# Value stage of a recommender tower: weight splits two at a time, output-projection waits pair by pair, another order of the sum banks

## What was changed

The order of the six sum banks swaps the two pairs of projection banks. The eight output-weight splits of tile 0, all placed between `weigh(0, 0)` and `values(0, 2, 0)` before, are placed two at a time behind the four value parts of groups 2 and 3. The first projection products wait for each pair of heads instead of all four pairs at the start; tile 0 keeps the full wait, as its bias product uses `o_acc[1][1]`.

```diff
-    sum_banks = [*pv_acc, *o_acc[0], *o_acc[1]]
+    sum_banks = [*pv_acc, *o_acc[1], *o_acc[0]]
...
             weigh(tile, 0)
-            if tile == 0:
-                late()
             values(tile, 2, 0)
             if tile == 0:
                 beside((2, 0))
+                late(0)
             values(tile, 2, 1)
+            if tile == 0:
+                late(1)
             weigh(tile, 1)
             values(tile, 3, 0)
+            if tile == 0:
+                late(2)
             if not last:
                 split(tile + 1, 0)
             values(tile, 3, 1)
+            if tile == 0:
+                late(3)
             if not last:
                 split(tile + 1, 1)
...
-            def late():
-                for i in range(HEADS):
-                    split_w(i)
+            def late(i):
+                for w in (2 * i, 2 * i + 1):
+                    split_w(w)
...
             def project(tile):
-                pe.wait_ge(oc_lo_out, pair_count(tile, GROUPS - 1, PAIRS - 1))
                 if tile == 0:
+                    pe.wait_ge(oc_lo_out, pair_count(tile, GROUPS - 1, PAIRS - 1))
                     bias()
...
                     for h in range(HEADS):
+                        if j == 0 and h % 2 == 0:
+                            pe.wait_ge(oc_lo_out, pair_count(tile, GROUPS - 1, h // 2))
```

More of the change, by code:

```diff
@@ L863, in heads, with order @@
         return x[:, i * 2:(i + 1) * 2, :].rearrange("p h (n b) -> p h n b", n=N)[:, :, :, g * G:(g + 1) * G]
-    def order(values, weigh, split, project, late=lambda: None, beside=lambda at: None):
+    def order(values, weigh, split, project, late=lambda i: None, beside=lambda at: None):
         for t in range(2):
```

## What the kernel has to compute

```python
vr = heads(sr @ Wv_r.T + bv_r)
vi = heads(si @ Wv_i.T + bv_i)
...
out_r = jnp.einsum('bhnm,bhmd->bhnd', w, vr).transpose(0, 2, 1, 3).reshape(Bsz, N, D)
out_i = jnp.einsum('bhnm,bhmd->bhnd', w, vi).transpose(0, 2, 1, 3).reshape(Bsz, N, D)
attn_r = out_r @ Wo_r.T + bo_r
attn_i = out_i @ Wo_i.T + bo_i
```

## The kernel as it stood

| what | us |
|---|---|
| time, median of 3 runs (3055.49 to 3058.26) | 3055.53 |
| the profiled execution's own time | 3054.33 |
| its span | 3052.4 |
| PE busy in the span | 2958.2 (97%) |
| DVE busy | 1344.3 (44%) |
| ACT busy | 1078.2 (35%) |
| value stage, first `values` product to last `project` product | about 2031.7 to 2490 |
| tile 0: DVE starts the eight `wo_lo` splits | 2049.47 |
| tile 0: end of the softmax on DVE (`soft`, L509) starts | 2059.19 |
| tile 0: input of tile 1, first half, lands and ACT starts its split | 2066.14 |
| tile 0: PE starts the bias product | 2079.66 |
| tile 0: PE starts the first `project` product | 2089.0 |

### Profiler output for the unedited kernel

How to read it: one execution, slowest core, us unless ns; L and a number is a source line. 1 busy time by engine, 2 the same in 40 slices (tenths; PEclk the granted TensorE clock), 3 DMA queues, 4 the chain that set the end, 5 groups by cost and what they waited for, 6 DMA issues and landing times. The chain is left out here.

```text
span 3052.4 us, 38824 instructions
## 1 busy us (share of the span) xinstructions
PE 2958.2 (97%) x15084; PEld 2434.2 (80%) x15084; DVE 1344.3 (44%) x1977; ACT 1078.2 (35%) x1579; POOL 1041.1 (34%) x505
## 2 busy tenths in 40 slices
PE   8999999999999999999999999989999989999997
PEld 7787788878787787887878888878787878887785
DVE  2103443400101333431125665674555446999963
ACT  2112222211211232232223333243334336888852
POOL 4444444444444444444433333342435310000100
PEclk9999999999999999999999999998999999999999
DMA  4322223343333222334431011003364353333610
GB/s 169 104 97 101 93 90 115 109 177 123 104 117 103 94 96 93 104 124 157 175 102 43 29 44 43 29 30 120 126 223 153 126 208 123 103 119 114 208 70 14
DMA packets 129802, 333.59 MB, mean 109 GB/s; under 512 B 16002, under 2 KB 64130, under 8 KB 118404
## 3 DMA queue, kind: packets, MB, share of 16 engines
q1 hardware_dynamic: 119652, 282.46, 26.8%
q0 software_dynamic: 10016, 49.35, 4.8%
HBM read 263.09 MB, written 68.69 MB: 109 GB/s over the span
## 5 line engine op out<-in xcount | busy, mean ns | idle before, releaser
L285 POOL TENSOR_TENSOR w_lo<-raw,w_hi 128x1024 fp32r<-128x1024 f32 x272 | 657.8, 2419 | 886.9 <-ACT w_hi L239 886.9
L239 ACT ACTIVATE w_hi<-raw 128x1024 fp32r<-128x1024 f32 x272 | 288.6, 1061 | 1150.4 <-PE acc L320 1123.2
L318 PE MATMUL acc<-w_hi,a_hi 128*128 128x512 f32 x1152 | 457.5, 397 | 26.4 <-DVE a_lo L347 15.9
L319 PE MATMUL acc<-w_lo,a_hi 128*128 128x512 f32 x1152 | 450.9, 391 | 0.0
L320 PE MATMUL acc<-w_hi,a_lo 128*128 128x512 f32 x1152 | 450.7, 391 | 0.0
L318 PEld LDWEIGHTS acc<-w_hi,a_hi 128*128 128x128 f32 x1152 | 217.4, 189 | 82.4 <-issue 16.3
L320 PEld LDWEIGHTS acc<-w_hi,a_lo 128*128 128x128 f32 x1152 | 217.4, 189 | 46.6
L319 PEld LDWEIGHTS acc<-w_lo,a_hi 128*128 128x128 f32 x1152 | 217.7, 189 | 43.2
L318 PE MATMUL acc<-a_hi,w_hi 128*128 128x512 f32 x512 | 201.1, 393 | 6.1 <-POOL w_lo L285 6.1
L318 PE MATMUL acc<-b_hi,w_hi 128*128 128x512 f32 x512 | 203.3, 397 | 1.8 <-DVE hid_i L400 1.8
L319 PE MATMUL acc<-a_lo,w_hi 128*128 128x512 f32 x512 | 200.6, 392 | 0.0
(11 more groups left out here) (380 smaller groups left out, 6707.3 us busy)
## 6 DMA issues: line engine op xcount, KB each, us to landing
raw<-enc_w SPq DMA_DIRECT2D x272, 512.0 KB, 3.4
s_raw<-s_t SPq DMA_DIRECT2D x32, 1024.0 KB, 7.1
a_t<-a_out SPq DMA_DIRECT2D x64, 512.0 KB, 4.6
qk_r_hi<-a_t POOLq DMA_DIRECT2D x32, 1024.0 KB, 5.1
late_w<-piece SPq DMA_DIRECT2D x18, 512.0 KB, 5.3
hid_r<-x_t SPq DMA_DIRECT2D x8, 1024.0 KB, 9.3
s_t<-hid_r SPq DMA_DIRECT2D x32, 256.0 KB, 3.7
s_t<-hid_i SPq DMA_DIRECT2D x32, 256.0 KB, 4.2
```

The source lines that it names most:

```text
L239: act.activation(w_hi[:, u % 2], raw[:, u % 2], ACT.Copy).then_inc(w_hi_done, 1)
L285: pool.tensor_tensor(w_lo[:, u % 2], raw[:, u % 2], w_hi[:, u % 2], ALU.subtract).then_inc(raw_free, 1)
L318: pe.matmul(acc[t][:, :], s_hi, m_hi, start=(k == 0), stop=False)
L319: pe.matmul(acc[t][:, :], s_hi, m_lo, start=False, stop=False)
```

## Expected

PE was taken to bound the kernel, so only its value-stage waits and the slow clock after them could be gained. Tile 0's 4 us plus the projection waits' 8 made 12 us, giving 3043.5 us, range 3038.5 to 3048.5.

## Timing with the edit

Change in run time: -0.48%.

The changed kernel took 3041.36 us (median of 5 runs, 3039.83 to 3043.48) against 3055.49 us for the kernel before in the same comparison: ratio 0.9952, 95% interval 0.9939 to 0.9964, so 11 to 19 us are gained. The profiled execution of after has a span of 3040.0 us (its own time 3042.01), 12.4 us under the 3052.4 of before.

The account below looks back on a forecast made before the run.

Parts of the forecast that it names:

- Projection waits: Last seven projections: waiting pair by pair hides 5.6 us, last tile starts about 1.7 us sooner; with clock together about 8.
- the clock term: Last tile's projection: the granted clock of 0.55 behind the wait may stay or partly go, worth up to 1.5 us.
- Tile 0: Value stage of tile 0: of about 9 us of PE waits, 4 us counted as gained by moving the splits.
- again for a bank, each with a slow clock after it: Tile 0: after about 4 us waiting for the next input, PE waits for a bank too, a slow clock following each.
- The other side: Tile 0 loses 4 us, and early projection products stalling in every tile eat the 8: 3059.5 us; no separate chance given.

Follow-up runs that it names:

- the splits in one block: The changed kernel, but all eight weight splits in one block behind values(0, 2, 0) and the softmax's end; ratio 0.9971 against the kernel before (0.9960 to 0.9982).

## Looking back

### Why the prediction was right, and which terms were off

**What moved the time.** The changed kernel is 12.4 us shorter in its trace and 11 to 19 us in timed runs. The main cause is that TensorE (PE), which bounds this stage, stands less behind VectorE's evictions, in two places that add up. In each of the last seven tiles the first projection products start on the first pairs of heads while VectorE (DVE) still writes the last ones: with the bank order and the pair waits alone, 7.5 us. In tile 0 the eight weight splits no longer stand in one block of 8.43 us ahead of a value eviction and the end of the softmax: with the splits moved alone, 5.5 us in each of two traces. VectorE's queue shows it: before, it stood idle 1.85 and 2.81 us behind the block, for a value part and an input that came late through it; after, the next input is there 9 us sooner and VectorE has no idle time in the tile. Together 13.0 us, and the same from the two complete traces.

**Projection waits: right in mechanism, 0.5 us too high.** The forecast was that the waits of tiles 1 to 6 vanish (5.6 us), that the last tile starts about 1.7 us sooner, and that up to 1.5 more come if the half clock behind the last wait goes, about 8 in all. Measured were 6.0 and 1.5. In the changed kernel's trace the clock term was nothing: the remaining wait of 1.50 us was still followed by a granted clock of 0.55 over 3.8 us, the same as behind 3.06 us before. With the bank order and the pair waits alone, the clock did stay up behind the same wait of 1.50 us, and 1.6 us more were gained by the end of the projection. It stayed up as well in one trace with the full wait of 3.06 us, that of the splits alone. So this term is not earned by the shorter wait, and it can't be counted on.

**The bank order alone is worth nothing: shown.** With the `sum_banks` line changed and nothing else the kernel took 1.0000 of before (0.9991 to 1.0009), and a tile 53.9 us, as before. That the pair waits need it follows from the code and was not run.

**Tile 0: right in direction and mechanism, sized too low.** The forecast was that VectorE, with nearly no idle time left, would end the next input's split at about 2064 and the last sums at about 2074.5, and that PE would wait some 4 us for the input. The trace has 2063.0, 2073.1 and 4.51, a little early, in part because the whole stage began 0.84 us earlier. The step that failed is that PE would wait "again for a bank, each with a slow clock after it": this wait did not come in the changed kernel. PE ran its next twelve products at a mean clock of 0.61 behind the 4.51 us, and by the time that it was through the banks were free. What came was 0.89 us for the last sums, ahead of the bias product. So the stage had 5.4 us of waits up to there in place of 8.5, and one slow stretch of value products in place of two (a granted clock of 0.53 behind 6.55 us and again 0.53 behind 1.98 us before), which is worth the other 2.4. That makes 5.5 us, where 4 of waits put at about 9 had been counted. The bank wait is real when PE comes sooner: with the second pair of splits moved on behind the sums of group 1, the input wait fell to 2.55 us and a bank wait of 1.37 appeared.

**The other side.** The rival forecast was that VectorE's fuller queue costs tile 0 some 4 us and that the early projection products stall between the pairs. Neither was seen: tile 0 gained, and in no trace did PE wait over 0.15 us inside a projection behind its first product.

**The sum.** 12 us were forecast from 4 and 8; 13.0 were measured in the changed stage from 5.5 and 7.5, one term 1.5 too low and the other 0.5 too high. The 12.4 of the whole span also hold 0.84 us gained ahead of the stage and 1.4 us lost in the last 10 us of the kernel, and neither place was touched by the change. That the span came within half a microsecond of the 12 forecast is thus partly luck; the medians are 14.1 us apart.

**What stays open.** The timed gain of the two parts, 3.4 and 5.5 us for the splits alone in two runs and 7.9 for the bank order and pair waits alone, is somewhat below that of the whole, 14.7 by its ratio, while their traces add up. The intervals are wide enough for that (0.6 to 8 and 5 to 12, against 11 to 19), and no run here narrows it. Whether the earlier start in tile 0 itself slows the bias product (10.4 us against 9.5) also stays open; the 0.8 us came back in the first projection.

### What to carry to other kernels

An optional piece of work in an engine's queue costs what it delays, not what it takes: put it behind the evictions and the tail that a load waits for, then look at which queue is now full. Here the place gave two thirds of the gain at the bias product, and small portions the rest. A wait for all of a group can be split only if the first consumer's output banks are none that the last producers still hold; here the order of the banks is what makes the finer wait legal, and alone it was worth nothing. When one engine's queue bounds a stretch, shortening it moves PE's stand to the next wait, and a PE that arrives sooner may only stand there.

### What the runs showed of the hardware

**A VectorE operation with both inputs in SBUF was held up while GpSimd built `blk`.** The same `wo_lo` subtraction of 128x512 took 675 ns alone and up to 2.4 us beside `blk`. The durations of the eight (minimum, median, maximum in ns), before and then with the second pair moved behind the sums of group 1:

```profile
L1178 DVE TENSOR_TENSOR wo_lo<-a_out,wo_hi x8: 675/677/2447, 2049.5 to 2057.2; 128x512 fp32r<-128x512 f32 x8
```

```profile
L1185 DVE TENSOR_TENSOR wo_lo<-a_out,wo_hi x8: 678/684/1182, 2051.5 to 2063.4; 128x512 fp32r<-128x512 f32 x8
```

Before, two of the eight took 2.45 and 2.44 us, at 2052.5 and 2054.9, beside GpSimd's two `blk` products from 2052.1 to 2056.8. That is 3.5 us of the block's 8.43. In the changed kernel 3.0 us of it are still lost, as its second pair took 1.87 and 2.48 us; with the pair moved 0.5 us were left. The profile counts this time as busy time of VectorE. The last split of before, beside GpSimd's indirect loads from 2056.9 on, took its 0.68 us. The Trainium skill, "SBUF — State Buffer", section "SBUF: two separate sides", states that VectorE and GpSimd take a shared port pair as an exclusive lock for a whole instruction, and that a VectorE operation with two SBUF inputs meets it against a GpSimd operation that reads SBUF. By that rule the sums that have one input in PSUM should not be held up, and the trace agrees: 0.41 us each beside `blk` in the kernel with the pair moved.

**The granted clock takes back part of what a shorter wait gives.** The bias product is 64 matmuls with two columns each, the same in every kernel, and took 9.2 to 12.2 us: 9.5 before, 10.4 after, 11.7 with the second pair moved and 12.2 with the splits in one block, the latter two at a mean granted clock of 0.60 and 0.57 (0.5 is 1.2 GHz, 1.0 is 2.4 GHz). PE was 100% busy all through it by the profile, and the clock fell inside it in each trace. So of 1.9 us between two start times of the bias product 0.6 were left at its end in one kernel, and 1.8 had become 3.7 in the other. The length went with the wait right ahead of it: 9.2 and 9.5 us in the two traces without one, 10.4 to 10.5 in three with 0.87 to 0.89 us, 11.7 to 12.2 in three with 0.93 to 0.95 us. That is an order seen in eight traces, and no run here shows its cause. The Trainium skill, "TensorE: Matmul & The Clock Gate", section "Part 1: The HAM clock gate", states that the low clock is the default and that activity releases it. The traces agree in so far as the low clock came back once PE did nothing but these two-column matmuls, although it was never idle among them.

**One and the same wait dropped the clock in some executions and not in others.** In tile 5 PE stands 1.5 to 1.6 us for `val_lo` in every kernel here, outside what was changed. In four of the eight traces the granted clock fell to the half behind it, in the other four it did not (between 2330 and 2350 us it was 1.00 before and 0.91 with the bank order alone), and the products behind it came 1.8 us later for that with the bank order alone. The length of the wait does not tell the two apart: 1.53 to 1.64 us where the clock fell, 1.46 to 1.62 where it did not. The wait ahead of the last tile's projection was like it: the clock fell behind 1.50 us in one trace and stayed up in three, fell behind 3.06 us in three and stayed up in one. Each such fall costs 1.6 to 1.8 us, which is a part of why spans of one kernel differ by several us, and why the gain of a part was read here from paired instructions and not from one span.
